# Logits of a gate taken by token: the activations as the stationary side of the matmul

### Which function is being tuned?

```python
x = x + L0_gnn(layernorm(x), ...)          # 3125 nodes of 256 values, 50000 edges, 8 relations
x = x + L0_ffn(layernorm(x)[None], ...)[0] # 4 experts, 2 chosen, and a shared MLP
x = x + L1_gnn(layernorm(x), ...)          # 16 relations, a GRU cell for each node
x = x + L1_ffn(layernorm(x)[None], ...)[0]

def L1_ffn(x, W1, b1, Wg, bg, Wd, bd):     # W1 256x1024, Wg 1024x8, Wd 8x1024x256
    H = gelu(x @ W1 + b1, approximate=False)
    probs = softmax(H @ Wg + bg)           # the logits of the change
    assign = argmax(probs)
    out = 0
    for e in range(8):
        out = out + where(assign == e, probs[:, e:e + 1] * (H @ Wd[e] + bd[e]), 0)
    return out
```

### What was edited?

The eight matmuls of the logits swap their operands: the slice of `H0` is now the stationary side and `Wg` (8 columns) the moving one. The result comes out as 128 tokens by 8, in the place from which VectorE reads. The copy by ScalarE, the small matmul with the identity, their two semaphores and the tile `lt` go; VectorE waits for the logit matmuls themselves.

```diff
@@ -204,7 +204,6 @@
     m.gn, at2 = carve(reg, at2, 2, P)
     m.H0, at2 = carve(reg, at2, MH, P)
     m.zeros, at2 = carve(reg, at2, 1)
-    m.lt, at2 = carve(reg, at2, P)
     flat, at2 = carve(reg[0:EP], at2, UNR * R16 // 2)
     m.hot_type = flat.bitcast(BF16).rearrange("p (t w) -> p t w", w=R16)
     flat, at2 = carve(reg[0:EP], at2, UNR * GWIN // 2)
...
@@ -1319,7 +1318,7 @@
                     pe.wait_ge(gelued, gdone.reg)
                     gdone.up(2)
                     for k in range(MH):
-                        mm = pe.matmul(m.ps[0:NE1, TURN, 2 * P:3 * P], m.Wg[:, k, :], m.H0[:, k, :],
+                        mm = pe.matmul(m.ps[:, TURN, 3 * P:3 * P + NE1], m.H0[:, k, :], m.Wg[:, k, :],
                                        start=(k == 0), stop=(k == MH - 1))
                     mm.then_inc(logit_task, 1)
                     for k in range(MH):
@@ -1328,11 +1327,6 @@
                             t.then_inc(flipped, 1)
                 if sweep:
                     s.sums(pe, 0)
-                if logit:
-                    pe.wait_ge(lt_done, ltready.reg)
-                    ltready.up()
-                    pe.matmul(m.ps[:, TURN, 3 * P:3 * P + NE1], m.lt[0:NE1, :], m.ident[0:NE1, 0:NE1],
-                              start=True, stop=True).then_inc(lb_task, 1)
                 if hid:
                     pe.wait_ge(evacuated, tready.reg)
                     tready.up()
...
@@ -1413,10 +1407,6 @@
                     ht.up()
                     act.activation(tT, m.ps[:, REL, 0:D].rearrange("p (c n) -> p c n", c=2), ACT.Copy
                                    ).then_inc(evacuated, 1)
-                if logit:
-                    act.wait_ge(logit_task, hfree.reg)
-                    hfree.up()
-                    act.activation(m.lt[0:NE1, :], m.ps[0:NE1, TURN, 2 * P:3 * P], ACT.Copy).then_inc(lt_done, 1)
                 if logit:
                     if not first(i, 7):
                         act.wait_ge(stored, rfree.reg)
@@ -1488,7 +1478,7 @@
                     v.tensor_tensor(acc, acc, m.ps[:, REL, D:2 * D].rearrange("p (c n) -> p c n", c=2), ALU.add
                                     ).then_inc(red, 1)
                 if logit:
-                    v.wait_ge(lb_task, lg.reg)
+                    v.wait_ge(logit_task, lg.reg)
                     lg.up()
                     v.tensor_tensor(m.logit1[:, one(i - 6), :], m.ps[:, TURN, 3 * P:3 * P + NE1].rearrange(
                         "p (o e) -> p o e", o=1), m.bg.rearrange("p (o e) -> p o e", o=1), ALU.add
```

More of the change, by code:

```diff
@@ L1219, in layer1 @@
      rooted, normed, h_turned, evacuated, hid_task, gelued, logit_task, logit_read, brz_ready,
-     lt_done, lb_task, flipped, rowed, stored) = (sem(s) for s in (
+     flipped, rowed, stored) = (sem(s) for s in (
          "loaded", "setup", "rel_task", "red", "rz_task", "n_task", "rz_read", "gate_step", "pre", "tanhed", "mix_step",
@@ L1223, in layer1 @@
          "logit_task", "logit_read", "brz_ready",
-         "lt_done", "lb_task", "flipped", "rowed", "stored"))
+         "flipped", "rowed", "stored"))
     s = Sweep(nc, ctx, m, io, 1)
@@ L1296, in _ @@
             pe.wait_ge(loaded, 16 * len(loads))
-            (covered, lread, red_in, rz_free, n_free, mixed, xread, hready, tready, hfree, gdone, ltready) = (
+            (covered, lread, red_in, rz_free, n_free, mixed, xread, hready, tready, hfree, gdone) = (
                 Level(pe, "c_" + n, k) for n, k in (
                     ("covered", 0), ("lread", 1), ("red_in", 3), ("rz_free", 1), ("n_free", 1), ("mixed", 3),
-                    ("xread", 1), ("hready", 1), ("tready", 1), ("hfree", 1), ("gdone", 2), ("ltready", 1)))
+                    ("xread", 1), ("hready", 1), ("tready", 1), ("hfree", 1), ("gdone", 2)))
             covered.up(s.adds * (2 + PG * 2))
@@ L1401, in _ @@
         def _(act):
-            rz, ht, pr, hidden_in, hfree, gfree, fl, rfree = (Level(act, "c_a" + n, k) for n, k in (
-                ("rz", 1), ("ht", 1), ("pr", 1), ("hid", 1), ("hfree", 1), ("gfree", 3), ("fl", 1), ("rfree", 32)))
+            rz, ht, pr, hidden_in, gfree, fl, rfree = (Level(act, "c_a" + n, k) for n, k in (
+                ("rz", 1), ("ht", 1), ("pr", 1), ("hid", 1), ("gfree", 3), ("fl", 1), ("rfree", 32)))
             act.wait_ge(setup, 1)
```

### What does the profiler show before the change?

How to read it: one execution, slowest core, us unless ns; L and a number is a source line. 1 busy time by engine, 2 the same in 40 slices (tenths; PEclk the granted TensorE clock), 3 DMA queues, 4 the chain that set the end, 5 groups by cost and what they waited for, 6 DMA issues and landing times. The chain is left out here.

```text
span 1492.9 us, 27228 instructions
## 1 busy us (share of the span) xinstructions
PE 1257.8 (84%) x8452; PEld 1103.5 (74%) x8452; DVE 580.2 (39%) x2028; ACT 338.0 (23%) x969; POOL 910.1 (61%) x940
## 2 busy tenths in 40 slices
PE   2657888888888888846889999999999999339997
PEld 2635666766776766636889999999999998238886
DVE  6433454545445545422234333334333332041221
ACT  1300122222222222330002222222222234102221
POOL 4577777777777776017777777777777730013443
PEclk9966799989989999975669999999999999759999
DMA  3321222222222221014333444434434423615553
GB/s 108 100 71 50 53 54 52 56 56 58 53 57 56 52 58 48 12 58 142 98 100 115 131 120 124 128 119 127 130 113 127 130 64 132 225 45 166 179 189 99
DMA packets 85136, 143.87 MB, mean 96 GB/s; under 512 B 32417, under 2 KB 56940, under 8 KB 84944
## 3 DMA queue, kind: packets, MB, share of 16 engines
q0 software_dynamic: 37504, 102.29, 24.0%
q1 hardware_dynamic: 44282, 37.57, 7.7%
q10 hardware_dynamic: 3286, 3.20, 0.7%
HBM read 117.10 MB, written 25.49 MB: 96 GB/s over the span
## 5 line engine op out<-in xcount | busy, mean ns | idle before, releaser
L571 POOL DMA_INDIRECT region<-h_table,src_now x392 | 391.0, 998 | 141.1 <-issue 106.3
L571 POOL DMA_INDIRECT work<-g_table,src_now x392 | 386.9, 987 | 118.7 <-issue 113.8
L598 PE MATMUL ps<-work 128*128 128x128 f32 x784 | 162.7, 329 | 103.6 <-DMA work<-g_table,src_now 82.8
L605 PE MATMUL ps<-region 128*128 128x48 f32 x1568 | 216.2, 294 | 33.8 <-DVE region L676 25.2
L605 PEld LDWEIGHTS ps<-region 128*128 128x128 f32 x1568 | 207.9, 212 | 38.5 <-DVE region L676 25.6
L598 PEld LDWEIGHTS ps<-work 128*128 128x128 f32 x784 | 118.2, 210 | 147.4 <-DMA work<-g_table,src_now 105.1
L699 DVE TENSOR_TENSOR region<-region,ps 128x128 f32 x392 | 112.9, 288 | 234.6 <-PE ps L598 187.2
L891 PE MATMUL ps<-work 128*128 128x256 f32 x400 | 121.0, 457 | 2.6 <-ACT work L1008 2.6
L1354 PE MATMUL ps<-work,region 128*128 128x128 f32 x800 | 100.9, 287 | 18.4 <-ACT work L1427 18.2
L1747 PE MATMUL ps<-region,work 128*128 x512 | 116.2, 380 | 0.0
L1354 PEld LDWEIGHTS ps<-work,region 128*128 128x128 f32 x800 | 96.2, 200 | 21.2 <-issue 18.6
(11 more groups left out here) (235 smaller groups left out, 1757.4 us busy)
## 6 DMA issues: line engine op xcount, KB each, us to landing
rows<-work SPq DMA_DIRECT2D x25, 512.0 KB, 3.2
region<-in_Wd SPq DMA_DIRECT2D x8, 1024.0 KB, 12.1
work<-g_table,src_now POOLq DMA_INDIRECT x392, 2.5
region<-h_table,src_now POOLq DMA_INDIRECT x392, 2.8
h_table<-work SPq DMA_DIRECT2D x25, 128.0 KB
rows<-x SPq DMA_DIRECT2D x25, 128.0 KB, 3.8
x<-in_x ACTq DMA_DIRECT2D x1, 3072.0 KB
g_table<-work SPq DMA_DIRECT2D x5, 320.0 KB, 2.5
```

Of the source, the lines that this page charges most:

```text
L571: g.indirect_dma_start(self.ring[:, j, :], None, self.table, bass.IndirectOffsetOnAxis(ap=self.m.src_now[:, j:j + 1], axis=0)).then_inc(se ...
L598: mm = pe.matmul(m.ps[:, k % 2, (j % SG) * P:(j % SG + 1) * P], self.ring[:, j, :], m.hot0[:, j % (2 * SG), :], start=True, stop=True)
L605: pe.matmul(m.ps[:, k % 2, c * GWIN:(c + 1) * GWIN], self.ring[:, j, c * P:(c + 1) * P], m.hot1[:, j, :], start=(j % SG == 0), stop=(j % S ...
```

### How fast was the old version?

| | |
|---|---|
| time, median of 3 | 1495.5 us (1487.28 to 1495.71) |
| the profiled execution | 1494.59 us, its span 1492.9 us |
| TensorE matmul, weight load | 1257.8 us (84%), 1103.5 us (74%) |
| GpSimd | 910.1 us (61%) |
| VectorE, ScalarE | 580.2 us (39%), 338.0 us (23%) |
| granted TensorE clock, mean | 0.887 |

### What was predicted before the run?

The prediction took TensorE to bound the kernel in the second graph layer. Its terms summed as 1495.5 - 8 + 26 = 1513 us; it predicted 1512 us, with a range from 1485 to 1533 us.

### Did it help?

Change in run time: +2.0%.

The changed kernel takes 1525.1 us (1517.06 to 1540.29, four runs) against 1495.44 us before (1487.28 to 1495.71), a ratio of 1.0195 with a 95% interval of 1.0167 to 1.0222. Its runs lie wider apart than those of the kernel before, and the profiled execution, at 1517.06 us, is the shortest of them.

The account below looks back on a forecast made before the run.

Parts of the forecast that it names:

- TensorE as the bound: In the second graph layer, 800 to 1240 us, TensorE bounds the kernel, busy 439.49 of 440 us.
- The saving from the swapped operands and the turning back that went: Logit matmuls and turning back in the second layer: 0.37 us a block, some 22 blocks on the path, 8 us.
- The part of the swap: Sixteen logit matmul records, loading 128 columns and moving 8, take 1.72 us instead of 1.85 us in each block.
- The cause of the falls, few moving columns: In the second layer, stretches moving few columns precede clock falls; 1.7 us of 8-column work adds one in most turns.
- The rival: TensorE's clock follows its busy time, not columns moved: no added fall, 8 us saved, 1487 us; no separate chance given.
- The columns of the whole stretch: 8-column logit matmuls between two 48-column runs make a thin stretch, with 1.7 us of 8-column work, longer than any before.
- The price and the number of the added falls: Second layer: an added clock fall in 16 of 20 turns, at 1.6 us each, about 26 us.
- the +18 us that its terms gave: Net change forecast for the second layer: 8 us saved against about 26 us of added clock falls.

### Why was the prediction right in its direction, and where its sizes were off?

**The main cause.** The swap turned sixteen TensorE records that moved 128 columns into sixteen that move 8, in an unbroken run of 1.7 us, and in many turns the clock of TensorE then fell from 2.4 to 1.2 GHz although the engine never idled. With nothing altered but the moving side repeated to 128 columns the kernel took 1479.63 us, and with 64 columns 1474.97 us, against 1491.67 us for the kernel before on the same chip; with 32 columns it took 1510.42 us. The changed kernel itself took 1525.1 us against 1495.44 us, and 1521.21 us against 1492.66 us when both were run again. In its trace 7 of 18 turns had such a fall, at 6.39 us each, 44.7 us against the 8.6 us that the swap saved in those 18 turns.

**TensorE as the bound: right.** From 800 to 1240 us it was busy 439.14 us of 440 after the change too, as it had been for 439.49 us before, and whatever its clock did went into the time.

**The saving from the swapped operands and the turning back that went, put at 0.37 us a block: right in kind, a little small.** An undisturbed turn fell from 21.49 to 21.01 us, 0.48 us. With the copy and the turning back kept it took 21.24 us, so the removal is worth 0.23 us and the swap of the operands 0.25 us. The part of the swap had been taken as 0.13 us; the logit matmuls alone gained 0.15 us (1.85 to 1.70), and another 0.09 us came ahead of them: they now start 0.28 us behind the layer norm's transposes (976.12 to 976.40), where it was 0.37 us before (963.07 to 963.44).

**The cause of the falls, few moving columns: right, and shown by the widths.** The prediction drew it from a clock of 0.52 in the kernel before, behind two runs of 48-column matmuls with TensorE fully busy. The rival, that the clock follows the busy time alone, would have given 1487 us. The page "TensorE: Matmul & The Clock Gate" of the Trainium skill says in its section "What's actually happening" that the gate is set "based on how busy the PE has been recently". Read as the profile's busy share, this fails here: the share was 100% from 895.6 to 906.9 us, where the clock was 0.50. What brought the long falls in these runs was how few columns the logit matmuls streamed and, as far as one kernel shows, that they stood in an unbroken run: with each of them followed by a transpose of 128 columns, the same instructions in another order, the kernel took 1482.75 us and its trace had no long fall. The columns of the whole stretch, which the prediction looked at, do not decide it alone, since they were the same there.

**The price and the number of the added falls: both missed.** The prediction had 16 added falls in 20 turns at 1.6 us each, 26 us. The trace has 7 in 18 turns at 6.39 us each, 44.7 us. The price had been taken from a fall of the kernel before that lasted 3.4 us; the new falls last some 13.6 us, through the transposes, the 48-column run and nearly all of the hidden layer. The number was a guess from the length of the thin stretch. Fewer short falls (3 in 18 turns where there had been 9) and a shorter first turn took back 10.8 us, a term that the prediction lacks, and the net over these turns is +25.3 us against the +18 us that its terms gave. That the predicted 1512 us came within 13 us of the measured 1525.1 us is in part luck: too many falls at too low a price nearly made up for each other, and 16 falls at the measured price would have been 102 us.

**What stays open.** Why a long fall outlives the 8-column matmuls by some 12 us (896.49 to about 908.9), with full 128-column work in its second half, is not settled. Nor is what decides which turns are hit: the same logit matmuls gave 7, 6 and, in a turn 0.23 us longer, 3 long falls in 18 turns. One trace holds a clue. In hit turns in a row the logit matmuls take 2.44, 2.52 and 2.60 us (from 894.20, 921.60 and 949.00 us), as the fall sets in earlier within them each time, and in the turn after those, at 976.40 us, they take 1.85 us and no fall comes. So the moment at which the work arrives may have a part in it, and the interleaved kernel, with a turn 0.3 us shorter, may owe some of its gain to that. No run took the 48-column runs away from beside the logit matmuls, so how much they contribute wasn't tried.

### What carries over to other kernels?

Where TensorE is the bound, look at how many columns the moving side streams before making it the narrow operand: the swap that saved 0.48 us in an undisturbed turn lost 6.39 us in every turn in which a long fall of the clock came. If the narrow side has to move, keep it from standing in an unbroken run; following each 8-column matmul with a 128-column transpose made the kernel take 1482.75 us in place of 1521.21 us, and on another chip, where the kernel before took 1491.67 us, repeating the operand to 64 columns brought it to 1474.97 us. Compare an untouched group of matmuls before and after (here the hidden layer, 100.9 to 121.3 us for the same 800 records): when it grows, look at the granted clock of that stretch, which was 0.88 here where it had been 0.96.

### What did the runs show of the hardware that was not expected?

- The clock fell to 1.2 GHz in stretches in which TensorE had no idle time at all: 0.50 for the 11.3 us from 895.6 to 906.9 us, in the changed kernel.
- Moving more was nearly free. Sixteen records that load 128 columns took 1.70 us with 8 moving columns and 1.78 us with 128.
- 64 columns behaved like 128 (no long fall in 18 turns) and 32 like 8 (7 in 18 in the traced run). In time 32 columns lay between, with a ratio of 1.0117 to the kernel before, against 0.9901 for 64 and 1.0195 for 8.
- At the lower clock a 48-column run took 3.41 us (898.23 to 901.64) against 1.82 us (979.01 to 980.83).
